# The first mixture of experts, computed sparsely, with results scattered to token rows and loaded back in order

### What is the reference?

```python
def _L0_ffn_ref(x, gate_w, expert_bias, sw1, sb1, sw2, sb2, rw1, rb1, rw2, rb2):
    N_ROUTED = 7
    ...
    sh = jax.nn.gelu(xf @ sw1 + sb1, approximate=False) @ sw2 + sb2
    sh = sh / N_SHARED
    logits = xf @ gate_w.T + jax.lax.stop_gradient(expert_bias)
    topv, topi = jax.lax.top_k(logits, TOP_K)
    w = jax.nn.softmax(topv, axis=-1)
    combine = jnp.sum(jax.nn.one_hot(topi, N_ROUTED, dtype=xf.dtype) * w[..., None], axis=1)
    h = jax.nn.gelu(jnp.einsum('td,edh->eth', xf, rw1) + rb1[:, None, :], approximate=False)
    out_e = jnp.einsum('eth,ehd->etd', h, rw2) + rb2[:, None, :]
    routed = jnp.einsum('te,etd->td', combine, out_e)
    return (sh + routed).reshape(b, s, d)
```

### What does the change do?

The second phase is made sparse. First the shared expert is computed for all sequences, with fp32r products of high and low parts, while the routing of all tokens is worked out and turned into two tables of row numbers (`x_index`: where the tokens of a tile stand, `y_index`: where its results go). Then 70 tiles of 128 tokens run, each with one expert. GpSimd issues one indirect gather (the tokens of a tile) and one indirect scatter (its results, to rows ordered by token) for each tile. At the end the results are loaded in order, weighted, added and normalized, and stored for the next phase.

The issue order of GpSimd:

```diff
+                rows_from = scratch_x2.rearrange("b t d -> (b t) d")
+                pool.wait_ge(places.s("index_"), 5)
+                for t in range(-4, N):
+                    if t >= 0:
+                        pool.wait_ge(S("y_taken0"), t + 1)
+                        nc.gpsimd.indirect_dma_start(sorted_y, bass.IndirectOffsetOnAxis(places.y_index[:, t:t + 1], 0),
+                                                     y[t % 3][:, :], None).then_inc(S(f"y0_sent{t % 3}"), 16)
+                    if t + 4 < N:
+                        pool.wait_ge(S("x_turned0"), t + 1)
+                        nc.gpsimd.indirect_dma_start(x[t % 4][:, :], None, rows_from,
+                                                     bass.IndirectOffsetOnAxis(places.x_index[:, t + 4:t + 5], 0)).then_inc(S(f"x0_tile{t % 4}"), 16)
```

TensorE in the tile loop, and what a tile does:

```diff
+                def turn_x(t):
+                    k = X[t % 2]
+                    pe.wait_ge(S(f"x0_tile{t % 4}"), 16 * (t // 4 + 1))
+                    pe.wait_ge(*k.free)
+                    for c in range(FT):
+                        i = nc.tensor.transpose(k.t[:, c * P:(c + 1) * P], x[t % 4][:, c * P:(c + 1) * P], ident[:, :])
+                    i.then_inc(S("x_turned0"), 1)
...
+                def up(t, e):
...
+                    nc.tensor.matmul(k.t[:, 0:D], ones_r[:, :], biases[:, 0, bass.DynSlice(e, 1), :].rearrange("p a n -> p (a n)"), start=True, stop=False)
+                    for c in range(FT):
+                        w = [wt[:, bass.DynSlice(e, 1), c, :].rearrange("p a n -> p (a n)") for wt in (w1_hi, w1_lo)]
+                        i = product(k.t[:, 0:D], (hi[:, c, :], lo[:, c, :]), w, False, c == FT - 1)
...
+                for t in range(N + 2):
+                    if t < N:
+                        experts[t] = nc.tensor.value_load(places.expert_i[0:1, t:t + 1], min_val=0, max_val=E0 - 1)
+                    if t + 1 < N:
+                        turn_x(t + 1)
+                    if t < N:
+                        up(t, experts[t])
+                    if 0 <= t - 1 < N:
+                        turn_h(t - 1)
+                    if t >= 2:
+                        down(t - 2, experts.pop(t - 2))
```

VectorE frees the result bank of a tile, which GpSimd waits for:

```diff
+                    if t >= 2:
+                        dve.wait_ge(S("down_m"), t - 1)
+                        dve.wait_ge(S(f"y0_sent{(t - 2) % 3}"), 16 * ((t - 2) // 3))
+                        v.tensor_copy(y[(t - 2) % 3][:, :], Y[t % 2].t[:, 0:D]).then_inc(S("y_taken0"), 1)
```

The order of the work ahead of the tiles ("s": a step of the shared expert, "l": logits of a sequence, "w": an expert's weights split, "marks": an eighth of the tables), and the loads at the end:

```diff
+            def start():
+                yield "w", E0
+                yield "s", -1
+                for b in range(BATCH):
+                    yield "l", b
+                    if b % 4 == 3:
+                        yield "c", b // 4
+                    if b >= 2 and b % 2 == 0:
+                        yield "s", b // 2 - 1
+                yield "ranks", 0
+                yield "s", 7
+                yield "w", 0
+                yield "s", 8
+                yield "places", 0
+                yield "w", 1
+                for q in range(8):
+                    yield "marks", q
+                    if q < 7:
+                        yield "s", 9 + q
+                    if 0 < q < 6:
+                        yield "w", q + 1
+                yield "index", 0
+                yield "s", BATCH
+                yield "s", BATCH + 1
...
+                def load_results(b):
+                    for k in range(2):
+                        row = 1 + (k * BATCH + b) * T
+                        nc.sync.dma_start(got[b % 4][k], rows_of(sorted_y[row:row + T])).then_inc(S(f"y_back{b % 4}"), 16)
+
+                for i in range(3):
+                    sp.wait_ge(S(f"y0_sent{i}"), 16 * len(range(i, N, 3)))
```

More of the change, by code:

```diff
@@ L30 @@
 TILES1 = BATCH * TT * 2 + E1 - 1
+TILES0 = BATCH * TT * 2 + E0 - 1
 ROOM = BATCH * T + P
@@ L95, in S @@
             return sems[name]
-        for name in ("x5_sorted0", "x5_sorted1", "blanked", "got0", "got1", "got2", "got3"):
+        for name in ("x5_sorted0", "x5_sorted1", "blanked", "got0", "got1", "got2", "got3",
+                     "x0_tile0", "x0_tile1", "x0_tile2", "x0_tile3", "y0_sent0", "y0_sent1", "y0_sent2"):
             S(name)
@@ L869, in route_exp @@
[L869 to L890, removed]
@@ L911, in second_phase, with split @@
[L911 to L916, removed]
+            def split(name, shape):
+                return sb(name + "_hi", shape, F32R), sb(name + "_lo", shape, F32R)
@@ new lines, in second_phase @@
+            ones = sb("ones0", [33, P])
+            ones_r = sb("ones0r", [33, P], F32R)
+            b1s, b1_load = weight(sb, "b1_0s", [P, FT], a["b1_0"][:, E0, :])
+            gate0, gate_load = weight(sb, "gate0", [P, FT, E0], k_rows(a["gate0T"], FT))
+            gbias, gbias_load = weight(sb, "gbias", [P, E0], a["gbias"].partition_broadcast(P))
+            xs, hs = ([split(f"{n}{i}", [P, FT, T]) for i in range(2)] for n in ("xs", "hs"))
+            h_s = sb("h_s", [P, FT, T])
+            x_tiles = sb("x0_tiles", [P, 4, D])
@@ new lines, in second_phase @@
+            x = [x_tiles[:, i, :] for i in range(4)]
+            x_split, h_split = ([[part[:, :, 0:P] for part in parts] for parts in both] for both in (xs, hs))
+            h = [h_s[:, i, :] for i in range(2)]
+            y = [sb(f"y0_tile{i}", [P, D]) for i in range(3)]
+            logits, tops, tops_i = (sb(n + "0", [P, 2 * 4, 8], dt) for n, dt in (("logits", FP32), ("tops", FP32), ("tops_i", U32)))
+            picked, apart0 = sb("picked0", [P, ROWS, 2]), sb("apart0", [P, ROWS])
+            share = [sb(f"share0{i}", [P, ROWS]) for i in range(2)]
@@ new lines, in second_phase @@
+            mean, rstd, stats = sb("mean0", [P, BATCH, TT, 2]), sb("rstd0", [P, BATCH, TT]), sb("stats0", [P, TT, 6])
+            x3T = [x_tiles[:, 2 * i:2 * i + 2, :] for i in range(2)]
+            places = Places(sb, "m", E0, N, x_sum[:, BATCH // 2:, :, :].rearrange("p b t d -> p (b t d)"))
+            got = [[raw[:, e, :, :] for raw in (w1_raw, w2_raw)] for e in range(4)]
+            US, YS, RANKS, FOUND, LOGITS = PS[0:2], PS[2:4], PS[4], PS[5], PS[6:8]
+            X, U, HT, Y = PS[0:2], PS[2:4], PS[4:6], PS[6:8]
@@ new lines, in second_phase, with product, up_s, down_s @@
+            w_at = {e: i for i, e in enumerate([E0] + list(range(E0)))}
+            def tensor_program():
+                def product(dst, x_at, w, start, stop):
+                    (xh, xl), (wh, wl) = x_at, w
+                    nc.tensor.matmul(dst, xh, wl, start=start, stop=False)
+                    nc.tensor.matmul(dst, xl, wh, start=False, stop=False)
+                    return nc.tensor.matmul(dst, xh, wh, start=False, stop=stop)
+                def up_s(s):
+                    k, (hi, lo) = US[s % 2], xs[s % 2]
+                    pe.wait_ge(S("xs_low"), s + 1)
+                    pe.wait_ge(S("w1_low0"), 1)
+                    pe.wait_ge(*k.free)
+                    for f in range(FT):
+                        for c in range(FT):
+                            w = [wt[:, E0, c, f * P:(f + 1) * P] for wt in (w1_hi, w1_lo)]
+                            i = product(k.t[:, f * T:(f + 1) * T], w, (hi[:, c, :], lo[:, c, :]), c == 0, c == FT - 1)
+                    i.then_inc(S("up_s"), 1)
+                    k.free = S("gelu_s"), s + 1
+                def down_s(s):
+                    k, (hi, lo) = YS[s % 2], hs[s % 2]
+                    pe.wait_ge(S("hs_low"), s + 1)
+                    pe.wait_ge(S("w2_low0"), 1)
+                    pe.wait_ge(S("biases"), 1)
+                    pe.wait_ge(*k.free)
+                    for tt in range(TT):
+                        at = k.t[:, tt * D:(tt + 1) * D]
+                        nc.tensor.matmul(at, ones_r[:, :], biases[:, 1, E0, :], start=True, stop=False)
+                        for f in range(FT):
+                            i = product(at, [p_[:, f, tt * P:(tt + 1) * P] for p_ in (hi, lo)], [wt[:, E0, f, :] for wt in (w2_hi, w2_lo)],
+                                        False, f == FT - 1)
+                    i.then_inc(S("down_s"), 1)
+                    k.free = S("ys_taken"), s + 1
+                for what, i in start():
+                    if what == "s" and real(i):
+                        up_s(i)
+                    if what == "s" and real(i - 1):
+                        down_s(i - 1)
+                    if what == "l":
+                        k = LOGITS[i // 4 % 2]
+                        pe.wait_ge(S("gate_dma"), 48)
+                        pe.wait_ge(S(f"x2_load{i}"), 16)
+                        if i % 4 == 0:
+                            pe.wait_ge(*k.free)
@@ L937, in tensor_program @@
[L937 to L947, removed]
@@ L958, in tensor_program @@
[L958 to L969, removed]
@@ new lines, in turn_h, with down @@
+                def turn_h(t):
+                    k = HT[t % 2]
+                    pe.wait_ge(S("gelu"), t + 1)
+                    pe.wait_ge(*k.free)
+                    for f in range(FT):
```

(212 more changed lines are left out.)

351 lines of the change are left out of this document (212 added, 139 removed).

### Where does the old version spend its time?

The page is one execution under the profiler, slowest core; times in us unless marked ns, Lnnn a source line. Parts: engine busy times, 40 slices in busy tenths (PEclk is TensorE's granted clock), DMA queues, the critical chain, the costliest instruction groups (busy, mean ns, idle before and its releaser), DMA issues. The chain is left out here.

```text
span 3689.8 us, 50800 instructions
## 1 busy us (share of the span) xinstructions
PE 3001.3 (81%) x18248; PEld 2093.2 (57%) x18248; DVE 2373.3 (64%) x3993; ACT 1778.0 (48%) x4084; POOL 1266.6 (34%) x794
## 2 busy tenths in 40 slices
PE   4778888988888888876899998878888888737990
PEld 3344445555544454544588886556666666526980
DVE  3999899989999999995334333244554554523336
ACT  3566666566666666654233332234444445423435
POOL 2566555555556555561000000111212212232006
PEclk8889889899888898987799999789999999958995
DMA  2033333212333333322211111234334434334224
GB/s 73 34 64 59 66 63 69 60 42 59 63 67 64 69 62 68 66 55 38 69 38 37 35 35 61 68 71 100 95 88 103 96 90 98 83 102 142 78 70 137
DMA packets 286953, 261.50 MB, mean 71 GB/s; under 512 B 74826, under 2 KB 262498, under 8 KB 283634
## 3 DMA queue, kind: packets, MB, share of 16 engines
q1 hardware_dynamic: 280178, 240.42, 27.2%
q0 software_dynamic: 6528, 17.83, 1.5%
HBM read 180.05 MB, written 78.12 MB: 70 GB/s over the span
## 5 line engine op out<-in xcount | busy, mean ns | idle before, releaser
L710 POOL TENSOR_TENSOR hs<-u,b_all 128x1024 f32<-128x1024 f32 x256 | 607.1, 2372 | 545.0 <-DVE hs L485 343.6
L485 DVE TENSOR_TENSOR_SCAN hs<-dA,hs 128x1024 f32<-128x1024 f32 x256 | 678.3, 2649 | 63.9 <-ACT dA L584 42.6
L335 PE MATMUL bank<-hs,ident 128*128 128x512 f32 x1024 | 572.1, 687 | 3.6 <-DVE hs L496 3.6
L584 ACT ACTIVATE dA<-delta,w_A_log 128x255 f32<-128x255 f32 x1024 | 433.7, 506 | 82.3 <-DVE hs L485 81.9
L593 ACT ACTIVATE bank<-bank,nmaxC 128x256 f32<-128x256 f32 x512 | 228.4, 446 | 339.4 <-DVE nmaxC L506 339.2
L496 DVE TENSOR_TENSOR hs<-hs,bank 128x1024 f32<-128x1024 f32 x256 | 312.6, 1221 | 25.5 <-DVE hs L485 0.5
L335 PEld LDWEIGHTS bank<-hs,ident 128*128 128x128 f32 x1024 | 201.9, 219 | 169.5 <-issue 154.1
L944 PE MATMUL bank<-x2Tf,w 128*128 128x256 f32 x1024 | 246.6, 385 | 0.0
L1022 ACT ACTIVATE hid<-bank,w_b 128x256 f32<-128x256 f32 x256 | 107.3, 471 | 288.6 <-PE bank L944 288.3
L954 PE MATMUL bank<-w,hid 128*128 128x256 f32 x1024 | 240.8, 379 | 0.0
L1005 DVE SCALAR_TENSOR_TENSOR x_sumf<-bank,combM,x_sumf 128x256 f32<-128x256 f32 x224 | 97.7, 477 | 188.1 <-PE bank L954 188.1
(11 more groups left out here) (375 smaller groups left out, 6943.2 us busy)
## 6 DMA issues: line engine op xcount, KB each, us to landing
b_all<-scratch_b SPq DMA_DIRECT2D x64, 512.0 KB, 3.8
scratch_q<-q_parts SPq DMA_DIRECT2D x96, 128.0 KB, 2.0
q_packed<-scratch_q SPq DMA_DIRECT2D x96, 128.0 KB, 4.8
scratch_q<-k_parts SPq DMA_DIRECT2D x96, 128.0 KB, 7.1
k_packed<-scratch_q SPq DMA_DIRECT2D x96, 128.0 KB, 5.1
x_tile<-sorted_x SPq DMA_DIRECT2D x71, 128.0 KB, 2.0
sorted_y<-y_tile SPq DMA_DIRECT2D x71, 128.0 KB, 1.7
ctxT<-in_ctxT SPq DMA_DIRECT2D x32, 256.0 KB, 6.5
```

The source lines that it names most:

```text
L335: i = nc.tensor.matmul(Y[half].t[:, :], ident[:, :], flat(hs[(g - 1) % 3][:, 2 * half:2 * half + 2, :]), start=state == 0, stop=state == N ...
L485: nc.vector.tensor_tensor_scan(flat(h[:, :, :]), flat(dA[g % 2][:, :, :]), flat(h[:, :, :]), 0.0, ALU.mult, ALU.add).then_inc(S("scanned"), 1)
L584: i = nc.scalar.activation(dA[(g + 1) % 2][:, d, 1:], delta[b % 2][:, d, 1:], ACT.Exp, scale=A[:, d, (g + 1) % NS:(g + 1) % NS + 1])
L710: nc.gpsimd.tensor_tensor(hs[(g + 2) % 3][:, :, :], u[b % 2][:, :, :], b_all[:, (g + 2) % 8, :].unsqueeze(1).broadcast_to([P, DT, T]), ALU ...
```

### How fast was the old version?

| what | value |
|---|---|
| median of 3 runs | 3695.11 us (3690.25 to 3696.78) |
| the profiled execution | 3691.07 us |
| its span | 3689.8 us |
| PE (TensorE) busy | 3001.3 us (81%) |
| DVE (VectorE) busy | 2373.3 us (64%) |
| ACT (ScalarE) busy | 1778.0 us (48%) |
| POOL (GpSimd) busy | 1266.6 us (34%) |
| first up product of the first experts, all sequences (PE, x1024) | 246.6 us |
| down product (PE, x1024) | 240.8 us |

### What did the forecast say?

A loop closed by GpSimd's issue order was to bound the tiles at 8.0 us each; 95 + 560 + 68 = 723 us against 500 gave about 3918 us. Predicted: 3915 us, between 3790 and 4030 us 8 times in 10.

### What happened to the run time?

The edit cost 10.7% of the run time.

| kernel | median, us | range, us | runs |
|---|---|---|---|
| before | 3695.95 | 3690.25 to 3704.08 | 4 |
| changed | 4088.68 | 4085.1 to 4101.25 | 4 |

The ratio is 1.1067, with a 95% interval of 1.1034 to 1.1099: the changed kernel is 393 us slower. The forecast was slower by 220 us, 3915 us with a range up to 4030, so the direction held and the time lies outside the range.

What follows compares the result with a forecast made beforehand.

Steps and rivals of the forecast that it cites:

- what bounded the kernel before: In the first experts before the change, TensorE was the bound: 476.2 of 480 us busy at full clock, phase about 500 us.
- the loop and its wait: In the tiles, the gather of tile t+4 follows tile t's scatter, so nothing overlaps the transfer: 4.9 us wait per tile.
- TensorE's step in the loop: In each tile, TensorE's own work: 2.1 us at full clock, put at 3.1 us for a granted clock of 0.61.
- the start: Ahead of the tiles, the shared expert, routing and tables were estimated at 95 us.
- the end: After the tiles, weighting and normalizing 16 sequences with plain loads was estimated at 68 us.
- The way to the other side: In the tiles, gathers run ahead and GpSimd's 2.5 us sets the tile: tiles 175 us, kernel near 3535; chance faster 0.06.

### Why the direction was right and the time was not

**The main cause, shown.** The changed kernel is 393 us slower (4088.7 against 3696.0 us) because GpSimd issues the gather of tile t+4 behind the scatter of tile t's result, and TensorE needs tile t+4 directly after it has made that result. Each of the 70 tiles then takes 10.0 us, 702 us in all. With the gathers issued ahead of the results the same 140 transfers, so not slow in themselves, were done in 217 us, and the kernel took 3604.3 us, which is faster than before the change (ratio 0.9769, 0.972 to 0.9818). Swapping the two issues of a step alone gave 3722.2 us (one run).

**Right: what bounded the kernel before.** The dense experts were 99% TensorE at full clock and their phase took 503 us. All of the change in time is in this phase: it took 413 us more, and the two spans differ by 410 us.

**Right: the loop and its wait.** I foresaw that nothing would overlap the transfer, and put copy, scatter's issue, gather and signals at 4.9 us. The chain of waits has 0.44 + 0.27 + 1.00 + 0.30 + 2.80 + 0.04 = 4.85 us. The Trainium skill ("DMA: Bandwidth & Descriptors", the section "Anatomy of one DMA — SWDGE (gpsimd) path") says that about 2.0 us of a transfer are fixed, mostly the wait for the receipt; no run here splits a transfer so. Its formula gives an estimated 2.3 us for these 128 KB, and the trace has 2.7 to 2.8 us from issue to landing. With the gathers ahead the same transfers hid behind TensorE's work of 2.9 us a tile.

**Wrong: TensorE's step in the loop.** The step that failed was the length of TensorE's own work in the loop. I had put it at 2.1 us at full clock, scaled from the second experts, and at 3.1 us in the loop, because a stretch of the kernel before with TensorE 42% busy had a granted clock of 0.61. Measured were 5.3 us, so a tile took 10.0 and not 8.0 us, and the tiles 702 and not 560 us. (2.1 us at 0.61 would have been 3.4 us, not 3.1; that slip is 24 us in seventy tiles and would not have closed the gap.) It had two errors in it:

- The step at full clock is 2.9 us (kernel with the gathers ahead, TensorE 100% busy at clock 1.00), not 2.1. I had scaled a tile of the second experts by the number and width of its products, and such a tile has no bias products. The chain shows that a step of 14 products has ten of 0.12 us, but each of the two bias products takes 0.31 and the product behind it 0.32 us. These four cost 0.8 us more than four others, which is the whole difference. Why they are dear was not tried.
- The clock in the loop was 0.52, although TensorE was busy 53% of the time. The 0.61 came from one stretch of 15 us in which TensorE stood idle for the first 7.9 us and worked almost without a pause after them; its mean says little of a pattern that repeats. That the idling lowers it was shown by filling the wait with 30 useless products for each tile: clock 0.97, the wait still 4.84 us, the step 3.15 us, the tiles 563.5 us and the kernel 3967.1 us (one run). So some 122 us of the 393 were the clock (138.5 us by the tiles of the two traces). The Trainium skill ("TensorE: Matmul & The Clock Gate", Part 1) puts it so that "the default state is throttled, and activity releases the throttle"; the tiles agree with it, 0.52 half idle and 0.97 filled.

How the two share the miss can be estimated: the forecast's own factor for the clock (3.1 for 2.1) makes 4.3 us of the real 2.9, so about 1.2 us of the 2.2 us missing in a tile's step are its size, and about 1.0 us is the clock.

**Wrong, smaller: the start.** I put shared expert, routing and tables at 95 us; the stretch took 148 us. From 1800 to 1870 us TensorE was 94% busy at clock 0.50. In the kernel with the gathers ahead the same order of work had 0.79 there, and its start took 122 us. So, as far as two traces tell, about half of the 53 us missing, 26 us, go with the clock, and the other 27 us would have been missing without it. Some 12 of these I had left out: until 1801 us the shared expert can't begin, because the biases are blanked, loaded and split first, and TensorE makes only 24 narrow routing products (5.3 us). With the routing products moved ahead of the shared expert the start was 15 us shorter in the trace, but the median time did not change measurably (4084.0 us). What decides the clock there is open. The Trainium skill's sentence above doesn't agree with this stretch: TensorE was active and its clock low.

**Right: the end.** Forecast 68 us, measured 66 us, for the loads in order, the weighting and the normalization. The 68 us were an estimate below the 89 us of the later phase's end, with no working of their own, so that they came this close is partly luck.

The sum is then 148 + 702 + 66 = 916 us where I had 95 + 560 + 68 = 723: of the 193 us missing, 142 are TensorE's step and 53 the start, less 2 at the end.

**The way to the other side.** I said that if the gathers ran ahead, GpSimd's 2.5 us would set the tile and the kernel would end near 3535 us. It ended at 3604.3 us: TensorE's 2.9 us set the tile and not GpSimd, whose two issues were covered, and the start took 122 and not 95 us.

### What carries over to other kernels?

When one engine issues both the loads for later tiles and the stores of finished ones, in program order, write down for each load which result stands in the queue ahead of it and when the consumer needs the load; four buffers were worth nothing here, because the load into the last of them was issued behind the result that comes just before its use. The remedy adds no work: issue the load first and let the store lag by some tiles (here the tiles became 485 us shorter by the order of two issues). This loop, which left TensorE idle half of the time, was paid for twice, once in the wait and once in the clock; for such a loop, work out the time with TensorE's own work at half clock too. And take a step's length from a row that has the same kinds of products: here two bias products and those behind them made 2.9 us of 2.1.

### What did the runs show of the hardware that I had not expected?

- TensorE's granted clock stayed at 0.52 with the engine busy 53% of the time in steps of 5 us between waits of 5 us. The busy share alone does not give the clock: with the two issues swapped TensorE was 85% busy at clock 0.78, with the waits filled 86% busy at 0.97.
- Clock 0.50 held for 70 us of the start with TensorE 94% busy. Of four traced executions with the same order of work there, three had 0.50 to 0.52 and one had 0.79.
- Adding 30 products for each tile made the kernel 122 us faster (3967.1 us, one run, against 4088.7 us).
- 140 indirect transfers of 128 rows of 1 KB each, gathers and scatters mixed in one queue, ran at 3.1 us a pair; in the steady part of this TensorE was busy for 192.0 of 192 us.
- A bias product (33 rows) and the product behind it took 0.31 and 0.32 us at full clock, where the others of 256 columns took 0.12 us.
